# The end of a slot's third product unit taking turns with the start of the output projection on TensorE

## The edit

The unit and the projection become generators that give out one matmul at a time. Where a slot has both a third unit and a projection, the unit's first eight matmuls run as before; then its last four are issued in turn with the projection's first four, and the projection's last eight follow. The projection's waits come with its first matmul, and each signal stays on the last matmul of its own product.

```diff
-            def unit(u, n, fresh=None):
+            def unit_steps(u, n, fresh=None):
...
-                        last = nc.tensor.matmul(acc[:, lane, :], fixed, moving,
+                        made = nc.tensor.matmul(acc[:, lane, :], fixed, moving,
                                                 start=(kt == 0 and i == 0), stop=(kt == KT - 1 and i == 2))
-                last.then_inc(unit_ready[lane], 1)
+                        if kt == KT - 1 and i == 2:
+                            made.then_inc(unit_ready[lane], 1)
+                        yield
+
+            def unit(u, n, fresh=None):
+                for _ in unit_steps(u, n, fresh):
+                    pass
...
-            def project(n, p, k):
+            def project_steps(n, p, k):
...
-                        last = nc.tensor.matmul(acc[:, 3, :], yt[:, blk, :],
+                        made = nc.tensor.matmul(acc[:, 3, :], yt[:, blk, :],
                                                 w[:, blk, PROJ0:WCOLS],
                                                 start=(blk == 0 and i == 0), stop=(blk == BLK - 1 and i == 2))
-                last.then_inc(proj_ready, 1)
+                        if blk == BLK - 1 and i == 2:
+                            made.then_inc(proj_ready, 1)
+                        yield
+
+            def project(n, p, k):
+                for _ in project_steps(n, p, k):
+                    pass
+
+            def unit_and_project(u, n, fresh, at, p, k):
+
+                unit_side, project_side = unit_steps(u, n, fresh), project_steps(at, p, k)
+                for _ in range(3 * KT - 4):
+                    next(unit_side)
+                for _ in unit_side:
+                    next(project_side)
+                for _ in project_side:
+                    pass
...
-                    if units[2] is not None:
+                    if units[2] is not None and before:
+                        unit_and_project(units[2], group, fresh, n, p, k)
+                    elif units[2] is not None:
                         unit(units[2], group, fresh)
-                    if before:
+                    elif before:
                         project(n, p, k)
```

## The computation

```python
# x (128, 64, 512), adj (64, 64), 16 heads of 32, per layer Wqkv (512, 1536), Wproj (512, 512)
def layer(x, Wqkv, bqkv, Wproj, bproj, adj):
    qkv = (x @ Wqkv + bqkv).reshape(b, n, 3, h, dh)
    q, k, v = jnp.transpose(qkv, (2, 0, 3, 1, 4))
    mask = adj + jnp.eye(n, dtype=adj.dtype) > 0
    scores = jnp.einsum('bhnd,bhmd->bhnm', q, k) * scale
    scores = jnp.where(mask[None, None], scores, jnp.finfo(scores.dtype).min)
    attn = jax.nn.softmax(scores, axis=-1)
    y = jnp.einsum('bhnm,bhmd->bhnd', attn, v)
    y = jnp.transpose(y, (0, 2, 1, 3)).reshape(b, n, e)
    return y @ Wproj + bproj

x = _layernorm(x + layer(x, ...L0..., adj))
x = _layernorm(x + layer(x, ...L1..., adj))
```

## Baseline

| | before |
|---|---|
| median of three runs | 1952.54 us |
| profiled execution | 1951.77 us, span 1949.8 us |
| TensorE (PE) busy | 1851.9 us, 95% |
| VectorE (DVE) busy | 1313.2 us, 67% |
| ScalarE (ACT) busy | 784.8 us, 40% |
| chain that ended last | PE 92% |
| mean granted TensorE clock | 0.976 of full speed |
| PE idle before the scores, ended by issue | 35.6 us, 16 times |
| PE idle before the transposes, ended by the mask addition | 16.9 us, 8 times |
| PE idle before the projection, ended by `yT_lo` | 4.2 us, 3 times |

### Its profile

One profiled execution on the slowest core, in us unless ns is written; L12 is line 12 of the kernel. 1 busy time (PEld: TensorE's weight loads), 2 busy tenths in 40 slices (PEclk: granted clock), 3 DMA queues, 4 the chain that ended last, 5 costly groups with the idle time before them and its releaser, 6 DMA issues.

```text
span 1949.8 us, 53214 instructions
## 1 busy us (share of the span) xinstructions
PE 1851.9 (95%) x23568; PEld 1459.5 (75%) x23568; DVE 1313.2 (67%) x1679; ACT 784.8 (40%) x1289; POOL 262.7 (13%) x395
## 2 busy tenths in 40 slices
PE   5999999999999999999899999999999999999976
PEld 4777777777777777777677777777777777777764
DVE  3577676676765767766777766767657676677765
ACT  3444344343443434444444443434434343344422
POOL 0011111111111111111211111111111111111111
PEclk9999999999999999999999999999999999999988
DMA  7222221222221222211522212222212222122111
GB/s 163 55 56 66 56 55 40 60 57 56 61 55 40 57 55 67 55 50 45 125 55 67 55 45 54 57 56 61 57 39 56 55 67 56 34 61 61 42 36 34
DMA packets 109920, 113.20 MB, mean 58 GB/s; under 512 B 7040, under 2 KB 72576, under 8 KB 109696
## 3 DMA queue, kind: packets, MB, share of 16 engines
q1 hardware_dynamic: 109696, 109.65, 22.2%
HBM read 76.07 MB, written 33.55 MB: 56 GB/s over the span
## 4 chain that ended last, share of the span: by engine, by line
PE 92%; issue 2%; ACT 2%; DVE 2%; DMA 1%; SPq 1%; ACTq 0%; POOLq 0%; POOL 0%; DVEq 0%
PE acc L300 58%; PE acc L389 17%; PE att L337 6%; PE att L325 5%; PE att L365 5%; ACT xT_hi L450 1%; ACT v_rows L466 1%; DMA bias_out<-in_L_gnn_bproj 0%; DVE probs L566 0%; DVE w_lo L619 0%; DMA w_raw<-in_L_gnn_Wqkv 0%; DVE stats L603 0%; DVE x_res L600 0%; ACT probsT L471 0%; DMA x_in<-in_x 0%
## 5 line engine op out<-in xcount | busy, mean ns | idle before, releaser
L457 ACT ACTIVATE qkT<-acc,bias_qkv 128x512 f32<-128x512 f32 x256 | 176.2, 689 | 758.9 <-PE acc L300 748.8
L300 PE MATMUL acc<-xT_hi,w_hi 128*128 128x512 f32 x1024 | 439.3, 429 | 21.7 <-DVE w_lo L619 17.3
L300 PE MATMUL acc<-xT_hi,w_lo 128*128 128x512 f32 x1024 | 413.7, 404 | 0.0
L300 PE MATMUL acc<-xT_lo,w_hi 128*128 128x512 f32 x1024 | 412.8, 403 | 0.0
L600 DVE TENSOR_TENSOR x_res<-acc,x_res 128x512 f32<-128x512 f32 x128 | 88.3, 690 | 323.1 <-PE acc L389 322.9
L466 ACT ACTIVATE v_rows<-acc 64x256 f32<-64x256 f32 x512 | 193.6, 378 | 251.9 <-PE acc L300 243.5
L300 PEld LDWEIGHTS acc<-xT_hi,w_hi 128*128 128x128 f32 x1024 | 198.3, 194 | 71.1 <-issue 18.3
L713 POOL TENSOR_TENSOR var_eps<-mean_var,epsilon 128x1 f32<-128x1 f32 x128 | 30.4, 237 | 1624.5 <-DVE mean_var L606 1624.5
L300 PEld LDWEIGHTS acc<-xT_hi,w_lo 128*128 128x128 f32 x1024 | 198.1, 193 | 48.7
L300 PEld LDWEIGHTS acc<-xT_lo,w_hi 128*128 128x128 f32 x1024 | 198.7, 194 | 38.1 <-issue 0.2
L580 DVE TENSOR_REDUCE row_sum<-probs 128x16 f32<-128x1024 f32 x128 | 154.9, 1210 | 103.1 <-ACT probs L477 103.1
(11 more groups left out here) (50 smaller groups left out, 2346.0 us busy)
## 6 DMA issues: line engine op xcount, KB each, us to landing
x_in<-in_x SPq DMA_DIRECT2D x64, 256.0 KB, 5.0
x_res<-in_x SPq DMA_DIRECT2D x64, 256.0 KB, 2.7
hidden<-x_res SPq DMA_DIRECT2D x64, 256.0 KB, 2.1
x_in<-hidden SPq DMA_DIRECT2D x64, 256.0 KB, 4.8
x_res<-hidden SPq DMA_DIRECT2D x64, 256.0 KB, 2.7
out<-x_res SPq DMA_DIRECT2D x64, 256.0 KB, 2.1
w_raw<-in_L_gnn_Wqkv SPq DMA_DIRECT2D x16, 256.0 KB, 5.1
qkT<-in_L_gnn_Wqkv SPq DMA_DIRECT2D x8, 256.0 KB, 8.7
```

Of the source, the lines that this page charges most:

```text
L300: last = nc.tensor.matmul(acc[:, lane, :], fixed, moving, start=(kt == 0 and i == 0), stop=(kt == KT - 1 and i == 2))
L457: nc.scalar.activation(qkT[:, par, u, :], acc[:, lane, :], ACT.Identity, bias=bias_qkv[:, layer, u:u + 1]).then_inc(unit_saved[lane], 1)
```

## A guess before measuring

The prediction took TensorE, busy 95% of the span, to bound the kernel. It summed 1952.5 + 9 (yT_lo) + 9 (mask addition) = 1970.5, say 1970 us, between 1958 and 1980; chance of slower 0.86.

## On the chip

The edit hardly moved the run time (+0.44%).

The kernel after takes 1961.90 us (median of nine runs, 1956.14 to 1963.37) against 1952.34 us before (nine runs): ratio 1.0044, 95% interval 1.0031 to 1.0058. By the medians it is 9.6 us slower; the quotient of the medians alone would be 1.0049. The profiled execution has a span of 1960.1 us against 1949.8.

The account below looks back on a forecast made before the run.

Parts of the forecast that it names:

- The wait for the mask addition: Next group's first pair: unit 11 ends 0.70 us later, so transposes wait about 0.56 us; 16 hand-overs, 9 us.
- The wait for `yT_lo`: Fourth pair of a group: projection begins 0.70 us earlier, TensorE short of yT_lo about 0.3 us; 30 slots, 9 us.
- The loops' edges: Some 14 of 30 hand-overs meet a loop edge or join where TensorE waits for issue anyway; 16 remain.
- the second wait: Next group's first transposes waiting for the mask addition, about 0.56 us in 16 hand-overs, 9 us.
- the first one: Projection's weights waiting for yT_lo in the fourth pair, about 0.3 us in 30 slots, 9 us.
- Banks in turn: Alternating unit and projection banks: nothing expected; opposite case 0.02 us shorter pitch, 20 us, giving 1933 us; faster 0.05.

## Looking back

### Why the direction was right and the sum nearly twice too large

The main cause of the measured outcome, 9.6 us by the medians (ratio 1.0044), is that two dependencies of TensorE became late where the fourth pair of a group meets the next group. With the turns kept in the fourth pair alone the kernel took 1.0043 times the time before, the whole loss; with the turns kept in the other three pairs it took 0.9992 times, no measurable change. A hand-over here is the way from the last projection matmul of a group's fourth pair to the first transposes of the next group; an edge is a hand-over at which the program jumps back to the start of a loop.

**The wait for the mask addition: right.** The prediction had the group's last unit, unit 11, end 0.70 us later, hence ScalarE's split of x, VectorE's `xT_lo`, its residual and its mask addition, hence the transposes that write the banks the mask addition reads: 0.56 us in 16 hand-overs, 9 us. The trace shows 0.35 to 0.56 us, mostly 0.47 us, in 18 hand-overs, 8.2 us, and no such wait at the ten edges, which the prediction had left out. With only this half left (unit 11 ends 0.70 us late, the projection begins one place early) the kernel took 1.0038 times the time before, and the traces lose the same 8.2 us there.

**The wait for `yT_lo`: right in kind, mis-sized.** The prediction said "TensorE is short of yT_lo by 0.24 us, about 0.3 us with the signal. There are 30 such slots: 9 us." (`yT_lo` is the operand that VectorE makes for the projection; a slot is here a fourth pair.) The lateness is as forecast: in one such slot the weight load, due at 408.00, came at 408.29. The step that failed is to charge it one to one. A load normally runs 0.23 us ahead of its own matmul, while the one before streams. Here the late load and its matmul both start at 408.29, the matmul only 0.06 us late, and the next matmul starts 0.11 us late on top of it (408.63, where 408.52 was due). The loss is 0.15 to 0.17 us in 28 of them and 0.53 us in one, 5.0 us in 29. With the projection begun six places early the load came 1.00 us late and the loss was 0.87 us: again about 0.13 us less than the lateness. With only this half of the change left, the projection begun as early as in the kernel after and unit 11 ending 0.23 us late, the kernel took 1.0015 times the time before. The Trainium skill, "TensorE: Matmul & The Clock Gate", section "Architectural detail: the array is 16× 32×32, not 1× 128×128", says that weight loads can be pulled ahead of matmuls in flight and that a matmul can begin before its load has ended. This trace agrees: load and matmul start at the same 408.29, with the load lasting 0.19 us.

**The loops' edges: half seen.** The prediction let the edges hide the second wait only and charged the first one in all 30 fourth pairs. Ten of these lead into a loop's edge, where the hand-over takes 65.7 us in all beyond an ordinary one in the kernel before: 21.5 us of it ahead of the scores, 24.7 us in a stand within the scores, and 18.7 us in the unit behind them, whose matmuls run in part 0.43 us apart at the lower granted clock (1.2 GHz) and not 0.23 us. What TensorE loses in the fourth pair ahead of an edge is taken back there: counted from the first attention matmul of that pair the scores behind the edge begin 8.75 us later in the kernel before and 8.76 us in the kernel after, though the projection ends 0.16 us later. With the projection begun six places early it ends 0.86 us later and the scores begin at 8.63 us; over eight traces these means lie from 8.62 to 8.85 us, so the 0.86 us are clear of the scatter and the 0.16 us are not. The fourth pairs of that run lose 25.3 us, its ten edges fall to 52.8 us, and the kernel takes 12.1 us more. In the kernel after the edges sum to 61.8 us, 3.9 us less than before; 5.0 + 8.2 - 3.9 = 9.3 us, close to the 9.6 us measured. Of the 3.9 us, 1.5 us lie ahead of the scores, where ten projections that end 0.16 us late would give 1.6 us; 0.6 us lie within the scores, and the rest, 1.8 us, almost all in the unit behind them. That other part is not settled: with the turns in the fourth pair alone both waits were there and the edges still took 64.5 us, and three traces without a late fourth pair differ by 1.1 us. The Trainium skill, "Runtime: NRT & Kernel Launch", section "Instruction fetch mechanics", states that a taken branch out of the fetched window waits for a fetch. The traces agree as far as they go: the stands sit at the loops' back branches, and at all eighty edges of eight traces a 16 KB transfer of instructions ends 1.8 to 2.1 us before the scores begin. That the scores wait for this transfer was not shown by an experiment.

**Banks in turn: right.** The prediction gave them nothing, from one step between two banks that took 0.23 us. In the kernel after the steps inside the turns are 0.23 to 0.24 us too, and the run with the turns in three pairs of four is not measurably different from the kernel before.

**The time.** Forecast 1970 us, measured 1961.9 us: the sum forecast was 9 + 9 = 18 us, the one measured 5.0 + 8.2 - 3.9 = 9.3 us. Of the difference the price of the late weight load is 4.0 us, the edges are 3.9 us, of which only the 1.5 us ahead of the scores agree with what the late projections would give back, and the mask addition is 0.8 us.

### What to carry to other kernels

When an in-order engine's instructions are reordered without removing any, list for both sides what each moved start waits for and what each moved end releases, and follow the released chain past the end of the stage: here the larger cost fell one slot later, on two other engines and back. Read slack at the weight load, but price it at the matmul: here a load 0.29 us late cost 0.16 us and one 1.00 us late 0.87 us. Before multiplying a small wait by its count, leave out the places where the engine stands anyway, at a loop's edge above all.

### What the runs showed of the hardware that had not been expected

A weight load that came 0.29 us late cost the matmul stream 0.16 us, and one that came 1.00 us late cost 0.87 us. A loop's edge costs TensorE about 6.6 us (65.7 us over ten) in this kernel: about 4.6 us in two stands, one ahead of the scores and one within them, and 1.9 us because part of the unit behind them runs at the lower granted clock, its matmuls 0.43 us apart. A projection that ended 0.86 us later did not make the scores behind the edge begin later (8.63 us after the attention's start, against 8.75 us), and one 16 KB transfer of instructions ended 1.8 to 2.1 us before the scores at every edge. Matmuls of 512 columns keep a pitch of 0.23 to 0.24 us whether the destination bank stays or changes with every matmul.
